# A routed expert layer: rows scattered to two places of a buffer and summed at the end, in place of scatters that add in memory

## The chip, the cores and the metric

The kernel runs on 1 core of a Trainium2 chip. A core has a matrix engine (PE, with PEld for its weight loads), a vector engine (DVE), an activation engine (ACT), GpSimd (POOL), a queue engine (SP) that issues transfers, and 16 DMA engines that serve them all. The metric is the device time of one execution in microseconds, as the median of several runs.

## The reference

The input is 32 batches of 128 rows of 128 numbers, 4096 rows in all. First comes a gated cross-attention with 16 heads, then a mixture of 8 experts of which each row uses two:

```python
x = x + jnp.tanh(g_xattn[0]) * _L0_xattn_ref(_layernorm(x), ctx_1024, ctx_1024, ...)
# _L0_ffn_ref, with x_flat = _layernorm(x) as 4096 rows:
probs = jax.nn.softmax(x_flat @ router_w + router_b, axis=-1)
top_w, top_idx = jax.lax.top_k(probs, 2)
comb = jnp.sum(top_w[..., None] * jax.nn.one_hot(top_idx, 8), axis=1)
for e in range(8):
    h = jax.nn.gelu(x_flat @ expert_up[e].T, approximate=False)
    output = output + comb[:, e:e + 1] * (h @ expert_down[e].T)
x = x + jnp.tanh(g_ffn[0]) * output
```

## The kernel before

All of x stays in SBUF as `x_all` (128 partitions x 32 batches x 128). The kernel is written engine by engine: each engine has its own program, and named semaphores order them. An instruction waits in its engine's program, and everything behind it on that engine waits too.

**Attention (to about 314 us).** 8 chunks of 4 batches. It ends by adding the attention to `x_all`. Of each finished chunk SP stores the rows to `out` (L272). DVE routes each row: it forms a record of 137 words (128 normalised numbers, 8 gate weights, the row's number) and two places, one in the region of each of its two experts in the DRAM table `records`. GpSimd sends a chunk's records there with 8 indirect DMAs of 128 rows (L381).

**Lead-in.** When the counts are known (`turns_ok`), SP writes for every expert one padding block of 384 records behind its last record (L278, 8 stores from `pad_rec`), then waits for all paddings and all sent records (L287 to L289), then loads the first block (L281). GpSimd issues three adding scatters of padding (L437).

**Expert loop.** Each expert takes its records in blocks of 384, three parts of 128 (`PARTS`); there are 25 blocks with these inputs. For a block PE does 12 matmuls up (L1120), the three transposes of the next block (L1105) and 24 matmuls down (L1129, 8 per part). ACT applies gelu (L586). DVE (`block_in`) copies the next block's weights and row numbers and its transposed rows out (L887 to L890), which lets SP load the block after that; then, per part, it waits until that part's previous scatter has landed (`added`), copies the row numbers to `ids` (L907), waits for the part's down matmuls and scales them into `y` (L909; `y` is the tile `probs` in the profile). GpSimd then scatters the part into `out` with an indirect DMA that adds to what is in memory (L449). A row has two experts, so two such additions go to one row of `out`; before an expert's first scatter GpSimd waits until the last expert's have landed (L443). After each of experts 0 to 3 DVE also splits the up weights of an expert four ahead (L874, L876).

**End.** SP waits for the last scatters (L298), and all engines meet at the end of the program (L100).

Of the kernel before, what the change touches and what calls it, by code (L numbers as in the profile page):

```python
# [23 lines left out]
F32 = mybir.dt.float32  # L24
F32R = mybir.dt.float32r
BF16 = mybir.dt.bfloat16
I32 = mybir.dt.int32
# [25 lines left out]
ID_AT = P + NE  # L53
REC = P + NE + 1
# [9 lines left out]
CONSTS = 10  # L64
FIRST, LAST = 2, NB + 2
QSCALE = float(HD) ** -0.5
# [31 lines left out]
def flamingo_block(nc, x, ctx_in, g_xattn, g_ffn, wq, bq, wk, bk, wv, bv, wo, bo, rw, rb, up, down, rec, out):  # L98
    ctx = ExitStack()
    with ctx:  # L100
# [78 lines left out]
        ids_all = sb("ids_all", [P, NB], I32)  # L179
# [5 lines left out]
        place_b = sb("place_b", [P, CH])  # L185
# [10 lines left out]
        meta_next = sb("meta_next", [P, PARTS, NE + 1])  # L196
        meta = sb("meta", [P, PARTS, NE + 1])
# [28 lines left out]
        sent = [sem("sent_even"), sem("sent_odd")]; turns_ok = sem("turns_ok"); pads_in = sem("pads_in")  # L226
# [3 lines left out]
        rows_in = sem("rows_in"); pool_went = sem("pool_went"); sp_went = sem("sp_went"); meta_now = sem("meta_now")  # L230
        dve_step = sem("dve_step"); pool_step = sem("pool_step")
# [4 lines left out]
        c_rows = ctx_in.rearrange("b s d -> s b d")  # L236


        @block.sync
        def _(sp):  # L240
# [63 lines left out]
        def _(pool):  # L304
# [8 lines left out]
            nc.gpsimd.iota(ids_all[:], pattern=[[P, NB]], base=0, channel_multiplier=1).then_inc(const_ok, 1)  # L313
# [5 lines left out]
            nc.gpsimd.iota(pad_rec[:, :, ID_AT:ID_AT + 1].bitcast(I32), pattern=[[P, PARTS], [0, 1]], base=ROWS,  # L319
                           channel_multiplier=1).then_inc(const_ok, 1)  # L320
# [51 lines left out]
            nc.gpsimd.indirect_dma_start(rec[:, :], bass.IndirectOffsetOnAxis(pad_rec[:, 0, ID_AT:REC].bitcast(U32), 0),  # L372
# [783 lines left out]
```

## Time and profile before

| what | us |
|---|---|
| median of 3 runs | 512.87 (512.83 to 514.8) |
| the profiled execution | 512.33 |
| its span, which the trace covers | 510.4 |
| attention and routing, to `turns_ok` | about 314 |
| first up matmul of the expert loop | 337.59 |
| last scatter of the expert loop starts | 503.29 |

The profile has one row per group of instructions, with the line of the kernel, the engine, what is written and what is read; "idle before" is what the engine waited for. POOL is busy 60% of the span, PE 85%, DVE 62%, ACT 60%. The time of an indirect DMA's row on POOL is the time that GpSimd is held by it; when its data has landed is told apart, in the rows on DMA issues. `w_raw` is the block that SP loads, `rows_sb` the gelu's output, `bank` a PSUM bank.

### The profile page before, as it was taken

How to read it: one execution, taken by the hardware profiler on the slowest of the kernel's cores; microseconds unless marked ns; L12 is line 12 of the kernel's file. 1: busy time of each engine (PE TensorE's matmuls, PEld its weight loads, DVE VectorE, ACT ScalarE, POOL GpSimd, SP SyncE). 2: the span in 40 equal slices, each digit the busy share in tenths (PEclk: the TensorE clock that was granted, in tenths of full speed). 3: DMA queues.
4: the chain of work that ended last, by engine and by line, in shares of the span. 5: the costliest groups of instructions: out<-in, count | busy, mean ns of one | idle time of the engine just before them, and what ended most of it. 6: DMA issues, size and time to landing. Idle time of an engine off the chain costs nothing.

```text
span 510.4 us, 14120 instructions
## 1 busy us (share of the span) xinstructions
PE 434.0 (85%) x4502; PEld 331.6 (65%) x4502; DVE 316.8 (62%) x1111; ACT 308.4 (60%) x890; POOL 305.7 (60%) x312
## 2 busy tenths in 40 slices
PE   3887899999999999999999957069978868979980
PEld 2554566666666666666666647059878868969870
DVE  3897457778788888878888968024443443334440
ACT  2777798888888888888898838014323313323330
POOL 4457724424484755828568176708677686668684
PEclk9999899999999999999999997569999999989996
DMA  4349100000010010101101022915454444535452
GB/s 134 109 127 296 48 1 2 22 3 22 14 48 6 29 37 18 48 0 33 32 17 49 9 77 83 134 41 78 59 70 59 60 54 60 77 45 69 67 61 26
DMA packets 43857, 28.34 MB, mean 56 GB/s; under 512 B 4256, under 2 KB 40736, under 8 KB 43824
## 3 DMA queue, kind: packets, MB, share of 16 engines
q0 software_dynamic: 13312, 9.68, 14.6%
q1 hardware_dynamic: 30512, 18.25, 14.2%
q8 instruction: 17, 0.28, 0.2%
q14 instruction: 16, 0.13, 0.1%
HBM read 14.26 MB, written 13.65 MB: 55 GB/s over the span
## 4 chain that ended last, share of the span: by engine, by line
PE 51%; issue 18%; DMA 11%; POOL 7%; DVE 6%; ACT 3%; POOLq 2%; SPq 0%; DVEq 0%; ACTq 0%
PE bank L1002 13%; PE bank L990 12%; PE bank L980 11%; DMA out<-probs,ids 8%; PE bank L976 6%; POOL out L449 6%; PE bank L1017 2%; DMA records<-record,places 2%; PE bank L1010 1%; POOL records L381 1%; DVE rows_sb L614 1%; PE bank L1019 1%; PE bank L1120 1%; PE bank L937 1%; POOLq L441 1%
## 5 line engine op out<-in xcount | busy, mean ns | idle before, releaser
L505 ACT ACTIVATE probs<-bank,nmax 128x128 f32<-128x128 f32 x512 | 143.8, 396 | 23.0 <-DVE nmax L652 23.0
L449 POOL DMA_INDIRECT out<-probs,ids x75 | 117.4, 1565 | 57.1 <-issue 40.9
L586 ACT ACTIVATE rows_sb<-bank 128x384 f32<-128x384 f32 x100 | 49.0, 490 | 127.8 <-PE bank L1120 125.6
L652 DVE TENSOR_REDUCE nmax<-bank 128x4 f32<-128x512 f32 x128 | 83.0, 686 | 38.0 <-PE bank L980 35.1
L381 POOL DMA_INDIRECT records<-record,places x64 | 63.4, 990 | 50.3 <-DVE places L775 34.6
L1129 PE MATMUL bank<-KT,rows_sb 128*128 128x128 f32 x600 | 74.9, 278 | 7.4 <-DVE probs L909 6.9
L528 ACT COPY probsT<-bank 128x512 f32<-128x512 f32 x128 | 75.7, 619 | 7.6 <-PE bank L990 6.0
L1129 PEld LDWEIGHTS bank<-KT,rows_sb 128*128 128x128 f32 x600 | 69.9, 192 | 10.8 <-DVE probs L909 8.7
L990 PE MATMUL bank<-ident,probs 128*128 128x128 f32 x512 | 71.0, 282 | 0.0
L990 PEld LDWEIGHTS bank<-ident,probs 128*128 128x128 f32 x512 | 55.8, 142 | 17.9 <-issue 17.9
L980 PE MATMUL bank<-Kx,Qx 32*128 32x512 f32 x384 | 61.8, 425 | 0.0
L907 DVE COPY ids<-meta 128x1 int32<-128x1 int32 x75 | 11.3, 151 | 77.1 <-DMA out<-probs,ids 76.8
L347 POOL TENSOR_TENSOR Kx<-KT,nth_mask 128x1024 fp32r<-128x1024 f32 x31 | 58.7, 1892 | 0.0
L1002 PE MATMUL bank<-probsT,columns 128*32 128x128 f32 x1024 | 54.0, 283 | 0.7 <-ACT probsT L528 0.7
L346 POOL CAST Qx<-QT 128x256 fp32r (+1 forms) x31 | 12.5, 402 | 68.3 <-PE bank L980 68.2
L1002 PE MATMUL bank<-probsT,ones_slot 128*32 128x128 f32 x1024 | 51.6, 274 | 0.0
L980 PEld LDWEIGHTS bank<-Kx,Qx 32*128 32x128 f32 x384 | 31.1, 183 | 30.0 <-issue 27.1
L1120 PE MATMUL bank<-blkT,Qx 128*128 128x384 f32 x168 | 34.4, 356 | 8.3 <-DVE blkT L890 8.2
L976 PE MATMUL bank<-causal,ident_b 128*128 128x512 bf16 x128 | 38.4, 382 | 3.5 <-ACT QT L484 1.9
L1120 PEld LDWEIGHTS bank<-blkT,Qx 128*128 128x128 f32 x168 | 30.2, 197 | 10.0 <-issue 10.0
L1002 PEld LDWEIGHTS bank<-probsT,columns 128*32 128x32 f32 x1024 | 22.8, 108 | 19.5 <-issue 16.6
L1120 PE MATMUL bank<-blkT,Kx 128*128 128x384 f32 x132 | 27.6, 362 | 6.2 <-DVE blkT L890 6.2
(159 smaller groups left out, 627.6 us busy)
## 6 DMA issues: line engine op xcount, KB each, us to landing
w_raw<-records SPq DMA_DIRECT2D x26, 205.5 KB
x_all<-in_x SPq DMA_DIRECT2D x8, 256.0 KB, 2.8
rows_sb<-in_ctx SPq DMA_DIRECT2D x8, 256.0 KB, 3.1
down_raw<-in_L_ffn_expert_down SPq DMA_DIRECT2D x1, 2048.0 KB, 16.7
out<-x_all SPq DMA_DIRECT2D x8, 256.0 KB, 2.3
records<-pad_rec SPq DMA_DIRECT2D x8, 205.5 KB, 5.9
out<-probs,ids POOLq DMA_INDIRECT x75, 3.3
records<-record,places POOLq DMA_INDIRECT x64, 2.4
```

The source lines that it names most:

```text
L347: nc.gpsimd.tensor_tensor(Kx[:, p], KT[:, :, bass.ds(b * P, P)].unsqueeze(2).to_broadcast([P, 2, HG, P]), nth_mask[:].unsqueeze(1).unsquee ...
L381: nc.gpsimd.indirect_dma_start(rec[:, :], bass.IndirectOffsetOnAxis(places[:, turn, k, j:j + 1].bitcast(U32), 0), record[:, turn, j, :], N ...
L449: nc.gpsimd.indirect_dma_start(out[:, :], bass.IndirectOffsetOnAxis(ids[:, part:part + 1].bitcast(U32), 0), y[:, part, :], None, compute_o ...
L505: e = nc.scalar.activation(probs[:, p, h], bank[g][:, (h - HG * g) * P:(h - HG * g + 1) * P], ACT.Exp, bias=nmax[:, p, h:h + 1])
L528: nc.scalar.copy(probsT[:, g % 2], bank[4 + g % 2][:]).then_inc(pT_ok[g % 2], 1)
L652: nc.vector.tensor_reduce(nmax[:, p, HG * g:HG * g + HG], bank[g][:].rearrange("p (h k) -> p h k", h=HG), AX.X, ALU.max, negate=True).then ...
L976: mm(bank[h][:], ident_b[:], causal[:].rearrange("p h k -> p (h k)"), start=True, stop=False)
L980: m = mm(bank[h][:], Qx[rows, p, q_part, 0], Kx[rows, p, k_part].rearrange("p h k -> p (h k)"), start=False, stop=(k_part == REST))
L990: m = nc.tensor.transpose(bank[4 + g % 2][:, j * P:(j + 1) * P], probs[:, p, HG * g + j], ident[:])
L1002: m = mm(bank[6][32 * j:32 * j + 32, at:at + P], values[:, c:c + 32], probsT[:, g % 2, j * P:(j + 1) * P], start=(g == 0 and at == 0), sto ...
L1120: m = mm(bank[c][:, 0:TRIO], up_parts[e % AHEAD][:, w_part, c * P:(c + 1) * P], blkT[:, r_part], start=(w_part == r_part), stop=(r_part == ...
L1129: m = mm(down_bank[part][:, 0:P], hidden[:, c, part * P:(part + 1) * P], downT[:, FC * e + c], start=(c == 0), stop=(c == FC - 1))
```

## The change

1. The scatters of the loop copy instead of add. They go to a new DRAM buffer `halves` with two rows per row of x: row 2i is for the lower of its two experts, row 2i+1 for the higher. The record gets one more word, the higher of the row's two places (`HIGH_AT`); the row number in it is doubled and kept as a float. DVE forms the target as 2i + (higher place < end of this expert's region) in one instruction. GpSimd's waits for `added` at an expert's start are gone.
2. x is no longer stored during the attention. At the end SP loads all lower halves (8 DMAs of 256 KB) once everything ahead of the last expert has landed, and all higher halves once the last scatter has; DVE adds both to `x_all`, and SP stores the 8 chunks.
3. Only two experts are padded ahead of the first load; expert e+2 is padded behind the last load of expert e, and each padding has its own semaphore.

```diff
-ID_AT = P + NE
-REC = P + NE + 1
+HIGH_AT = P + NE
+ID_AT = P + NE + 1
+REC = P + NE + 2
+PADDED_AHEAD = 2
...
+        sums = halves[0:2 * ROWS, :].rearrange("(b s h) d -> h s b d", s=P, h=2)
+        lows, highs = (t[:, LEAD].rearrange("p (b d) -> p b d", d=P) for t in (QT, KT))
...
             sp.wait_ge(const_ok, CONSTS)
-            for part in range(PARTS):
-                sp.dma_start(out[ROWS + part * P:ROWS + part * P + P, :], pad_rec[:, part, 0:P]).then_inc(rows_in, 16)
-            with sp.Fori(0, NC) as c:
-                sp.wait_ge(x1_ok, CH * c + CH)
-                sp.dma_start(out[0:ROWS, :].rearrange("(b s) d -> s b d", s=P)[:, bass.ds(c * CH, CH), :],
-                             x_all[:, bass.ds(c * CH, CH), :]).then_inc(rows_in, 16)
             sp.wait_ge(turns_ok, 1)
-            for e in range(NE):
+            def pad_expert(e):
                 at = sp.value_load(end_at[0:1, e:e + 1], min_val=e * ROOM, max_val=e * ROOM + ROWS)
-                sp.dma_start(rec[bass.ds(at, TRIO), :].rearrange("(h p) c -> p h c", p=P), pad_rec[:]).then_inc(pads_in, 16)
+                sp.dma_start(rec[bass.ds(at, TRIO), :].rearrange("(h p) c -> p h c", p=P), pad_rec[:]).then_inc(pads_in[e], 16)
+
+            for e in range(PADDED_AHEAD):
+                pad_expert(e)
...
-                    sp.wait_ge(pads_in, 16 * NE)
                     sp.wait_ge(sent[0], SENT0 + 16 * NB)
                     sp.wait_ge(sent[1], 16 * NB)
+                sp.wait_ge(pads_in[e], 16)
+                before_last = done
                 with sp.Fori(0, n) as i:
                     sp.wait_ge(meta_ok, done + i + 1)
                     load_block(i * TRIO + e * ROOM)
+                if e + PADDED_AHEAD < NE:
+                    pad_expert(e + PADDED_AHEAD)
                 done = sp.snap(done + n)
 
             sp.wait_ge(meta_ok, done + 1)
             load_block(0)
             for part in range(PARTS):
+                sp.wait_ge(added[part], before_last * 16 + ADDED0)
+            for c in range(NC):
+                sp.dma_start(lows[:, CH * c:CH * c + CH], sums[0, :, CH * c:CH * c + CH]).then_inc(low_in[c], 16)
+            for part in range(PARTS):
                 sp.wait_ge(added[part], done * 16 + ADDED0)
+            for c in range(NC):
+                sp.dma_start(highs[:, CH * c:CH * c + CH], sums[1, :, CH * c:CH * c + CH]).then_inc(high_in[c], 16)
+            for c in range(NC):
+                sp.wait_ge(final_ok, c + 1)
+                sp.dma_start(out[0:ROWS, :].rearrange("(b s) d -> s b d", s=P)[:, CH * c:CH * c + CH],
+                             x_all[:, CH * c:CH * c + CH, :]).then_inc(rows_in, 16)
+            sp.wait_ge(rows_in, 16 * NC)
...
             pool.wait_ge(turns_ok, 1)
-            pool.wait_ge(rows_in, 16 * (NC + PARTS))
             for part in range(PARTS):
                 nc.gpsimd.indirect_dma_start(
-                    out[:, :], bass.IndirectOffsetOnAxis(pad_rec[:, part, ID_AT:REC].bitcast(U32), 0),
-                    pad_rec[:, part, 0:P], None, compute_op=ALU.add).then_inc(added[part], 16)
+                    halves[:, :], bass.IndirectOffsetOnAxis(ids[:, part:part + 1].bitcast(U32), 0),
+                    pad_rec[:, part, 0:P], None).then_inc(added[part], 16)
             for e in range(NE):
                 n = pool.value_load(turns[0:1, e:e + 1], min_val=1, max_val=MOST_TURNS)
-                for part in range(1, PARTS):
-                    pool.wait_ge(added[part], done * 16 + ADDED0)
-                    pool.sem_inc(pool_went, 1)
                 with pool.Fori(0, n) as i:
                     for part in range(PARTS):
                         pool.wait_ge(y_ok[part], done + i + 2)
                         pool.sem_inc(pool_went, 1)
                         nc.gpsimd.indirect_dma_start(
-                            out[:, :], bass.IndirectOffsetOnAxis(ids[:, part:part + 1].bitcast(U32), 0),
-                            y[:, part, :], None, compute_op=ALU.add).then_inc(added[part], 16)
+                            halves[:, :], bass.IndirectOffsetOnAxis(ids[:, part:part + 1].bitcast(U32), 0),
+                            y[:, part, :], None).then_inc(added[part], 16)
...
-                        nc.vector.tensor_copy(ids[:, part:part + 1], meta[:, part, NE:NE + 1].bitcast(I32))
+                        nc.vector.scalar_tensor_tensor(ids[:, part:part + 1], meta[:, part, NE:NE + 1], float((e + 1) * ROOM),
+                                                       meta[:, part, NE + 1:NE + 2], ALU.is_lt, ALU.add)
...
+            for c in range(NC):
+                at = slice(CH * c, CH * c + CH)
+                dve.wait_ge(low_in[c], 16)
+                nc.vector.tensor_tensor(x_all[:, at], x_all[:, at], lows[:, at], ALU.add).then_inc(low_added, 1)
+            dve.wait_ge(low_added, NC)
+            for c in range(NC):
+                at = slice(CH * c, CH * c + CH)
+                dve.wait_ge(high_in[c], 16)
+                nc.vector.tensor_tensor(x_all[:, at], x_all[:, at], highs[:, at], ALU.add).then_inc(final_ok, 1)
```

Three places show how the instructions stand. A register step or a load of a register stands as ISA, REGISTER_ALU or TENSOR_LOAD; brackets name the semaphores that an instruction waits for.

SP's program at the start of the expert loop, before: the last two of eight paddings, and the loop of expert 0 (lines of the kernel before).

```order
66 L277 TENSOR_LOAD end_at
67 L277 ISA x2
68 L278 ISA
69 L278 DMA records<-pad_rec 128x3x137
70 L285 TENSOR_LOAD turns
71 L285 ISA x2
72 L290 UNCONDITIONAL_BRANCH [waits sent_odd,sent_even,pads_in]
73 L290 ISA
74 L281 ISA [waits meta_ok]
75 L281 DMA w_raw<-records 128x3x137
76 L290 REGISTER_ALU
77 L290 COMPARE_AND_BRANCH
```

The same place after the change (lines of the changed kernel): the loop of expert 0 behind the second of two paddings, and the padding of expert 2 behind it.

```order
38 L286 TENSOR_LOAD turns
39 L286 ISA x2
40 L292 UNCONDITIONAL_BRANCH [waits pads_in0,sent_odd,sent_even]
41 L292 ISA
42 L282 ISA [waits meta_ok]
43 L282 DMA w_raw<-records 128x3x138
44 L292 REGISTER_ALU
45 L292 COMPARE_AND_BRANCH
46 L275 TENSOR_LOAD end_at
47 L275 ISA x2
48 L276 ISA
49 L276 DMA records<-pad_rec 128x3x138
```

Six paddings have moved from ahead of the first load to behind the last load of experts 0 to 5, and the first load waits for one padding only.

GpSimd's program at an expert's start, before (expert 1) and after: `added1` and `added2` are the waits for the last expert's scatters.

```order
219 L441 TENSOR_LOAD turns
220 L441 ISA x2
221 L443 ISA
222 L445 UNCONDITIONAL_BRANCH [waits added1,added2]
223 L445 ISA
224 L449 DMA out<-probs,ids 4480x128 [waits y_ok0]
225 L449 DMA out<-probs,ids 4480x128 [waits y_ok1]
226 L449 DMA out<-probs,ids 4480x128 [waits y_ok2]
```

After:

```order
220 L457 TENSOR_LOAD turns
221 L457 ISA x2
222 L458 UNCONDITIONAL_BRANCH
223 L458 ISA
224 L462 DMA halves<-probs,ids 8960x128 [waits y_ok0]
225 L462 DMA halves<-probs,ids 8960x128 [waits y_ok1]
226 L462 DMA halves<-probs,ids 8960x128 [waits y_ok2]
```

The wait between two experts has gone; each scatter waits only for its own `y`.

SP's program at the end, after the change; before, the load in row 127 was followed by the wait for the last scatters and the end.

```order
127 L282 DMA w_raw<-records 128x3x138 [waits meta_ok]
128 L302 ISA
129 L304 DMA QT<-halves 128x4x128 [waits added2,added1,added0]
130 L304 DMA QT<-halves 128x4x128 x7
131 L306 ISA
132 L308 DMA KT<-halves 128x4x128 [waits added2,added1,added0]
133 L308 DMA KT<-halves 128x4x128 x7
134 L311 DMA out<-x_all 128x4x128 [waits final_ok] x8
135 L102 UNCONDITIONAL_BRANCH [waits rows_in,blk_in]
```

24 DMAs of 256 KB now stand in one queue behind the last load; the second group of eight waits for the last scatters, and each of the third for a DVE addition.

## Rows read from the trace of the kernel before

**Rows 1.** The page: its span, and part 1, busy time by engine.

```profile
span 510.4 us, 14120 instructions
...
PE 434.0 (85%) x4502; PEld 331.6 (65%) x4502; DVE 316.8 (62%) x1111; ACT 308.4 (60%) x890; POOL 305.7 (60%) x312
```

**Rows 2.** The page, part 5: GpSimd's two kinds of scatter.

```profile
L449 POOL DMA_INDIRECT out<-probs,ids x75 | 117.4, 1565 | 57.1 <-issue 40.9
...
L381 POOL DMA_INDIRECT records<-record,places x64 | 63.4, 990 | 50.3 <-DVE places L775 34.6
```

**Rows 3.** GpSimd's timeline in the loop: start, length, instruction, idle before it.

```profile
345.03 1.56 POOL L449 DMA_INDIRECT out<-probs,ids  x1 [14.66 <-DVE probs L909]
...
360.08 1.56 POOL L449 DMA_INDIRECT out<-probs,ids  x1 [0.30 <-issue]
364.63 1.56 POOL L449 DMA_INDIRECT out<-probs,ids  x1 [2.99 <-issue]
...
503.29 1.55 POOL L449 DMA_INDIRECT out<-probs,ids  x1 [0.30 <-issue]
```

**Rows 4.** Timeline of PE, the first blocks of the loop.

```profile
337.59 4.20 PE L1120 MATMUL bank<-blkT,Kx 128*128 128x384 f32 x12 [1.41 <-DVE blkT L890]
...
344.64 2.33 PE L1120 MATMUL bank<-blkT,Kx 128*128 128x384 f32 x12
...
347.14 2.84 PE L1129 MATMUL bank<-KT,rows_sb 128*128 128x128 f32 x24
...
349.74 2.33 PE L1120 MATMUL bank<-blkT,Kx 128*128 128x384 f32 x12
...
354.83 2.33 PE L1120 MATMUL bank<-blkT,Kx 128*128 128x384 f32 x12
```

**Rows 5.** Timeline of DVE and PE at the first boundary, and the last y.

```profile
357.61 0.15 DVE L907 COPY ids<-meta 128x1 int32<-128x1 int32 x1 [0.68 <-DMA out<-probs,ids]
...
361.00 2.36 PE L1120 MATMUL bank<-blkT,Kx 128*128 128x384 f32 x12 [0.83 <-DVE blkT L890]
...
501.27 0.34 DVE L909 TENSOR_SCALAR probs<-bank,meta 128x128 f32<-128x128 f32 x1
```

**Rows 6.** The chain that ended last, in order of time, in the lead-in.

```profile
323.73 8.46 DMA records<-record,places
332.61 2.56 DMA w_raw<-records
```

**Rows 7.** Stretches: busy time by engine, then PE clock, DMA share, GB/s.

```profile
42.00:44.00 2.00, 1.34 (x9) 0.78 (x8) 1.79 (x7) 2.00 (x5) 0.45 (x1) 1.00 1.04 299
...
88.00:90.00 2.00, 2.00 (x41) 1.44 (x30) 1.71 (x13) 2.00 (x9) 0.00 (x0) 1.00 0.25 74
...
319.00:321.00 2.00, 0.00 (x0) 0.00 (x0) 0.00 (x0) 0.00 (x0) 1.60 (x2) 0.50 1.21 165
...
329.00:331.00 2.00, 0.00 (x0) 0.00 (x0) 0.00 (x0) 0.00 (x0) 1.37 (x1) 0.50 1.16 81
```

**Rows 8.** The page, part 6: DMA issues, KB each, us to landing.

```profile
x_all<-in_x SPq DMA_DIRECT2D x8, 256.0 KB, 2.8
...
out<-x_all SPq DMA_DIRECT2D x8, 256.0 KB, 2.3
...
out<-probs,ids POOLq DMA_INDIRECT x75, 3.3
records<-record,places POOLq DMA_INDIRECT x64, 2.4
```

**Rows 9.** The program's end, line L100: durations in ns, first and last start.

```profile
L100 POOLq DRAIN  x1: 7862/7862/7862, 502.3 to 502.3; - x1
L100 SPq DRAIN  x1: 13/13/13, 506.8 to 506.8; - x1
```

**Rows 10.** Timeline: a GpSimd copy at the start, a 128x512 DVE operation.

```profile
5.91 0.29 POOL L369 COPY cenT<-w_raw 128x128 f32<-128x128 f32 x1 [0.42 <-DMA w_raw<-in_L_xattn_Wo]
...
306.21 0.69 DVE L716 TENSOR_TENSOR record<-cen,rstd 128x512 f32<-128x512 f32 x1
```

More of the change, by code:

```diff
@@ L63 @@
 SMALL = 16 * 8
-CONSTS = 10
+CONSTS = 11
 FIRST, LAST = 2, NB + 2
+PADDED_AHEAD = 2
 QSCALE = float(HD) ** -0.5
@@ L95, in after_loop, with flamingo_block @@
         self.base, self.n = self.start + turns * steps_per_body, 0
-def flamingo_block(nc, x, ctx_in, g_xattn, g_ffn, wq, bq, wk, bk, wv, bv, wo, bo, rw, rb, up, down, rec, out):
+def flamingo_block(nc, x, ctx_in, g_xattn, g_ffn, wq, bq, wk, bk, wv, bv, wo, bo, rw, rb, up, down, rec, halves, out):
     ctx = ExitStack()
@@ L195, in flamingo_block @@
         blkT = sb("blkT", [P, 2, TRIO], F32R)
-        meta_next = sb("meta_next", [P, PARTS, NE + 1])
-        meta = sb("meta", [P, PARTS, NE + 1])
+        meta_next = sb("meta_next", [P, PARTS, NE + 2])
+        meta = sb("meta", [P, PARTS, NE + 2])
         ids = sb("ids", [P, PARTS], I32)
@@ L225, in flamingo_block @@
         place_ps = sem("place_ps"); place_read = sem("place_read"); record_ok = sem("record_ok")
-        sent = [sem("sent_even"), sem("sent_odd")]; turns_ok = sem("turns_ok"); pads_in = sem("pads_in")
+        sent = [sem("sent_even"), sem("sent_odd")]; turns_ok = sem("turns_ok"); pads_in = [sem(f"pads_in{e}") for e in range(NE)]
         blk_in = sem("blk_in"); blk_ps = sem("blk_ps"); blkT_ok = sem("blkT_ok"); blk_lead = sem("blk_lead"); up_lead = sem("up_lead"); up_split = sem("up_split"); meta_ok = sem("meta_ok")
@@ L230, in flamingo_block @@
         rows_in = sem("rows_in"); pool_went = sem("pool_went"); sp_went = sem("sp_went"); meta_now = sem("meta_now")
+        low_in = [sem(f"low_in{c}") for c in range(NC)]; high_in = [sem(f"high_in{c}") for c in range(NC)]; low_added = sem("low_added"); final_ok = sem("final_ok")
         dve_step = sem("dve_step"); pool_step = sem("pool_step")
@@ L312, in _ @@
             nc.gpsimd.memset(ones_b[:], 1.0).then_inc(const_ok, 1)
-            nc.gpsimd.iota(ids_all[:], pattern=[[P, NB]], base=0, channel_multiplier=1).then_inc(const_ok, 1)
+            nc.gpsimd.iota(ids_all[:], pattern=[[2 * P, NB]], base=0, channel_multiplier=2,
+                           allow_small_or_imprecise_dtypes=True).then_inc(const_ok, 1)
+            nc.gpsimd.iota(ids[:], pattern=[[P, PARTS]], base=2 * ROWS, channel_multiplier=1).then_inc(const_ok, 1)
             nc.gpsimd.iota(room_at[:], pattern=[[ROOM, NE]], base=0, channel_multiplier=0,
@@ L318, in _ @@
                                     pattern=[[1, P]], channel_multiplier=-1).then_inc(const_ok, 1)
-            nc.gpsimd.iota(pad_rec[:, :, ID_AT:ID_AT + 1].bitcast(I32), pattern=[[P, PARTS], [0, 1]], base=ROWS,
-                           channel_multiplier=1).then_inc(const_ok, 1)
+            nc.gpsimd.iota(pad_rec[:, :, ID_AT:ID_AT + 1], pattern=[[2 * P, PARTS], [0, 1]], base=2 * ROWS,
+                           channel_multiplier=2, allow_small_or_imprecise_dtypes=True).then_inc(const_ok, 1)
             for m in (ident, ident_b):
@@ L371, in _ @@
             pool.wait_ge(const_ok, CONSTS)
-            nc.gpsimd.indirect_dma_start(rec[:, :], bass.IndirectOffsetOnAxis(pad_rec[:, 0, ID_AT:REC].bitcast(U32), 0),
+            nc.gpsimd.indirect_dma_start(rec[:, :], bass.IndirectOffsetOnAxis(ids[:, 0:1].bitcast(U32), 0),
                                          pad_rec[:, 0, :], None).then_inc(sent[0], SENT0)
@@ L717, in record_rows @@
                                                    ALU.mult))
-                chain.step(nc.vector.tensor_copy(record[:, turn, :, ID_AT].bitcast(I32), ids_all[:, bass.ds(c * CH, CH)]))
+                chain.step(nc.vector.tensor_copy(record[:, turn, :, ID_AT], ids_all[:, bass.ds(c * CH, CH)]))
             def route_logits(c):
@@ L770, in place_rows @@
                 chain.wait()
-                chain.step(nc.vector.tensor_reduce(place_b[:], place[:], AX.X, ALU.max))
+                place_b = record[:, turn, :, HIGH_AT]
+                chain.step(nc.vector.tensor_reduce(place_b, place[:], AX.X, ALU.max))
                 chain.step(nc.vector.tensor_reduce(place_s[:], place[:], AX.X, ALU.add))
                 chain.wait()
-                chain.step(nc.vector.tensor_tensor(places[:, turn, 0], place_s[:], place_b[:], ALU.subtract))
-                nc.vector.tensor_copy(places[:, turn, 1], place_b[:]).then_inc(record_ok, 1)
+                chain.step(nc.vector.tensor_tensor(places[:, turn, 0], place_s[:], place_b, ALU.subtract))
+                nc.vector.tensor_copy(places[:, turn, 1], place_b).then_inc(record_ok, 1)
             def step(i, j, first, chunk=None, placed=None, turn=None, sent_chunks=None, ends=False):
@@ L1150 @@
         args.append(nc.dram_tensor(f"in_{name}", a.shape, mybir.dt.from_np(a.dtype), kind="ExternalInput").ap())
-    y = nc.dram_tensor("out_0", (ROWS + TRIO, P), F32, kind="ExternalOutput").ap()
+    y = nc.dram_tensor("out_0", (ROWS, P), F32, kind="ExternalOutput").ap()
     rec = nc.dram_tensor("records", (NE * ROOM, REC), F32).ap()
-    flamingo_block(nc, *args, rec, y)
+    halves = nc.dram_tensor("halves", (2 * (ROWS + TRIO), P), F32).ap()
+    flamingo_block(nc, *args, rec, halves, y)
     r = run_bass_kernel_spmd(nc, [arrays], core_ids=[0])
-    return r.results[0]["out_0"][:ROWS].reshape(NB, P, P)
+    return r.results[0]["out_0"].reshape(NB, P, P)
```

3 lines of the change are left out of this document (1 added, 2 removed).

## The prediction, made before the change was run

> **What bounds the kernel now.** I read the page first: the span is 510.4 us and PE is busy for 85% of it [rows 1], an average over two stages that tells little. So I went by stage. Up to about 314 us the attention runs, which the change hardly touches. Then comes a lead-in to the expert loop, then 25 blocks of 384 records (75 scatters, 3 to a block), then the end.
>
> In the loop, GpSimd's timeline is the row to read. An accumulating scatter holds GpSimd for 1565 ns [rows 2], the next starts 0.30 us later, so three cost 3 x 1.86 = 5.58 us a block. At an expert's first scatter GpSimd sits idle for about 3 us (2.99 in the boundary shown; 7 such places): the scatter starts 4.55 us after the one before, not 1.86 [rows 3]. First to last start is 503.29 - 345.03 = 158.3 us. 74 pitches of 1.86 are 137.6, and 7 x 2.7 more make 156.5: GpSimd alone explains the loop. PE's timeline says what the loop could do: where GpSimd was not yet behind, the first of the 12 up matmuls of three blocks in a row start at 344.64, 349.74 and 354.83, 5.09 apart, and PE is busy from one to the next (up, three transposes, down) [rows 4]. The third is already the first block of expert 1, so PE pays nothing for a boundary. The following one starts at 361.00, late, because DVE's y waited at L907 for a landing until 357.61 [rows 5].
>
> In the lead-in, the chain of waits has the last record scatter at 323.73 taking 8.46 us to land, where the median is 2.4 [rows 6, 8]; only then does SP load the first block. Meanwhile the eight padding stores keep the DMA engines at a share of 1.16 to 1.21 [rows 7].
>
> **The change, step by step**, against the profiled execution: 512.33 us, of which 510.4 are span and 1.93 lie around it. The median of the runs is 0.54 more.
>
> *Lead-in.* Two paddings instead of eight stand ahead of the first load. They are the first that SP issues once `turns` is known (about 315), and eight kept the engines full to about 331, some 2 us each, so two are through by 320 and the queue is clear before 323.73. The last scatter then lands in the median 2.4: 8.46 - 2.4 = 6.1 us gained, all on the path, since SP, PE, DVE and ACT wait there for nothing else. First up matmul at 337.59 - 6.1 = 331.5. Bounds: 0 (the slow landing has another cause, GpSimd's three scatters right behind it) to 6.1. I take 6.1, as the full engines explain it.
>
> *Loop, GpSimd.* Plain scatters of about the same 128 rows exist: L381 takes 990 ns [rows 2]; with the same 0.30 behind it that is 3 x 1.29 = 3.9 us a block, below PE's 5.09. The boundary wait on `added` is gone. A plain scatter lands in 2.4, not 3.3 [rows 8], so DVE's wait at L907, a block later, has some 2 us to spare even for the third part. PE is then the bound: from the first up matmul 7.05 us to the second (PE's clock is at its lower level there, as now), 23 x 5.09 to the last, and 5.8 to the end of the last y (down ends 349.98 - 344.64 = 5.34 behind up, y 0.34 and a hand-over) [rows 4, 5]. That is 129.9 us; now it is 501.61 - 337.59 = 164.0. Gain 34.1. Bounds: if a plain scatter costs GpSimd as much as an accumulating one, the pitch stays 1.86 and only the boundary waits go, a gain of about 20.
>
> What the rows show here is a difference on GpSimd itself, 1565 against 990 ns for equal row counts. The Trainium skill, DMA: Bandwidth & Descriptors, section "Anatomy of one DMA", puts most of the fixed 2 us of such a DMA into the write receipt and calls descriptor generation small; by that, dropping the accumulate would shorten the landing and not GpSimd's own time, and the result would be the first rival's. The trace speaks against it, as GpSimd's own time is what spaces these scatters.
>
> *Loop, SP.* Six paddings move behind the last load of experts 0 to 5, in the same queue. Each issues one small load of `end_at`, a register step and one DMA of 384 rows; about 2 us of engine time. SP has 5.09 us between loads; DVE frees the buffer just after one block's transposes and PE comes back for the next 5.09 later, which leaves some 4 us, and a load lands in 2.56 [rows 6]. So I count nothing; with that cover gone it would be up to 1 us at each of six places, +6.
>
> *Small edits, at nothing.* The eight stores of x to `out` leave the attention stage, where the engines were at a share of 0.25 [rows 7] and nobody waited for them. One more iota on GpSimd at the start: ahead of the copy of the last weight it idles 0.42 us [rows 10]; without that cover it would be under 0.3 us, the length of that copy. `ids` becomes one DVE operation for another of the same 128x1 size (0.15 us now), at a place where DVE waits anyway [rows 5]. Records grow from 137 to 138 words.
>
> *The end.* Now it is 510.4 - 501.61 = 8.8 us: the last scatter lands about 506.6, SP is through at 506.8, and then everything waits for GpSimd's drain, which ends near 510.2 [rows 9]. After the change the last y ends at 331.5 + 129.9 = 461.4. DVE hands over parts about 2.84 / 3 = 0.95 us apart and GpSimd takes them 1.29 apart, so the third scatter starts some 0.75 later. Landing: 2.4 when plain, more beside the load of the lows; I take 3.3, the row for the accumulating one; ends 2.4 to 8.46. SP's hand-over 0.35. So the loads of the highs are issued 4.4 us behind the last y.
>
> The highs are 8 DMAs of 256 KB, 512-byte rows; the stores to `out` are 8 more. Rates for such rows: the weight load with 512-byte rows ran at 299 GB/s with full engines; a store moved 74 GB/s at a share of 0.25, again about 300 when full [rows 7]. One DMA of 256 KB is 0.87 us of that, and 2.8 us to landing as a load, 2.3 as a store [rows 8]. All share SP's one queue, and I take them as served in order: highs 8 x 0.87 = 7.0 + about 1 ahead; then the stores queue right behind, each after its DVE add (0.69 [rows 10]): 8 x 0.87 = 7.0, and 1.4 for the last to land. 16.4 us. With 0.3 to the end, since GpSimd's drain of some 7 us has then passed: 4.4 + 16.4 + 0.3 = 21.1, a loss of 12.3.
>
> The lows cost nothing: SP issues them when the last block has been taken over, about 7.5 us ahead of the last y; 2.1 MB at 300 GB/s take 7 and land at about 463.3, and eight adds of 0.69 are through by 467, before the first high (about 468.6). Without that cover they would cost 7.
>
> For the last scatter beside that load the nearest row is the one that landed in 8.46 beside full engines. The Trainium skill, HBM Reference, section "Latency", gives an access 0.2 us on average and 2 at high load; an estimate from it is 1.8 more than 2.4, which would move the sum by 1 us.
>
> **Sum:** -6.1 - 34.1 + 12.3 = -27.9. 512.33 - 27.9 = 484.4 for a profiled execution, 485 for the median.
>
> **The rivals.**
> (1) *The plain scatter holds GpSimd as long as before.* First scatter 345.03 - 6.1 = 338.9, 74 x 1.86 later the last, 476.6, + 3.3 + 0.35 + 16.4 + 0.3 + 1.93 = 498.9, about 499.4 as a median. For it: L449 and L381 differ also in table width and source. Against: rows 2. 0.08.
> (2) *Another wait fills the loop:* a load behind a padding, or L907 waiting for a landing; 0.5 us a block or more: 485 + 12 = 497. Against: in the three blocks at 5.09 loads and accumulating scatters ran beside each other. 0.10.
> (3) *The lead-in stays:* 491. 0.08.
> (4) *Slower than before, by the end alone:* lows, highs and stores, 6.3 MB in one queue, run far below 300 GB/s. They start about 454; to end past 513 (slower by 0.5%, about what a measurement of this kernel can tell from no change) they would have to run at 6.29 MB / 56 us, below 113 GB/s. For it: full engines moved as little as 81 GB/s in the lead-in [rows 7], and the halves are read with every second row left out. Against: those were rows of 548 bytes and adding scatters, and plain 512-byte rows ran at 300. At 110 GB/s: 516. 0.05.
>
> **Chances.** Forecast 0.69 (478 to 493), rivals 0.08, 0.10, 0.08, 0.05. Range 477 to 498: it holds the forecast and rivals 2 and 3, its lower end is a last landing of 2.4 and an end some 5 us shorter where stores overlap loads; rivals 1 and 4 are left out. Faster by over 0.5%: 0.93; within 0.5%: 0.02 (rival 4 near its point of decision); slower: 0.05.
>
> **What would show it.** Last record scatter lands in 2 to 3 us and the first up matmul stands near 331.5; scatters to `halves` take about 1 us on GpSimd and its idle time ends with DVE's y; up matmuls 5.1 us apart, boundaries included; last y near 461; then some 20 us with only DMA and DVE adds. Wrong if the scatters still take 1.56, if PE waits for a load behind a padding, or if the DMA share is full at far below 300 GB/s at the end.

## The result, and the profile after

The changed kernel took a median of 485.92 us (484.87 to 489.06, 5 runs) beside 514.14 (512.83 to 516.15, 5 runs) for the kernel before on the same chip: ratio 0.9466 [0.9441, 0.9491]. Forecast: 485.0. Its profiled execution was the slowest of the five, 489.06 us with a span of 487.3, so sizes are also read from a second profile of the same kernel (run after_again below, 486.43 and 484.2).

The stages in us. The kernel before is the execution of [rows 1]; its `turns`, the counts that start the lead-in, are written at 314.01, and its last y ends at 501.61.

```profile
314.01 0.16 DVE L869 TENSOR_SCALAR turns<-turns_i 1x8 int32<-1x8 int32 x1
```

| stage | before | after | after_again | forecast change | measured change |
|---|---|---|---|---|---|
| start to `turns` | 314.01 | 314.97 | 313.42 | 0 | +1.0 / -0.6 |
| `turns` to first up matmul | 23.58 | 18.30 | 17.82 | -6.1 | -5.3 / -5.8 |
| first up matmul to end of last y | 164.02 | 133.65 | 133.69 | -34.1 | -30.4 / -30.3 |
| end of last y to end | 8.79 | 20.38 | 19.27 | +12.3 | +11.6 / +10.5 |

The page of the changed kernel: span, busy time, queue rows (packets, MB, share of 16 engines), the two kinds of scatter. In all rows of the changed kernel `QT<-halves` are the loads of the lows (the lower halves) and `KT<-halves` those of the highs.

```profile
span 487.3 us, 14089 instructions
...
PE 425.7 (87%) x4502; PEld 329.2 (68%) x4502; DVE 328.1 (67%) x1127; ACT 308.5 (63%) x890; POOL 259.5 (53%) x313
...
q0 software_dynamic: 4576, 9.71, 5.7%
...
PE 78%; DVE 6%; DMA 5%; ACT 3%; issue 3%; POOL 2%; SPq 1%; POOLq 0%; DVEq 0%; ACTq 0%
...
L462 POOL DMA_INDIRECT halves<-probs,ids x75 | 72.6, 967 | 68.0 <-DVE probs L924 51.9
...
L398 POOL DMA_INDIRECT records<-record,places x64 | 63.8, 996 | 50.5 <-DVE places L789 34.8
```

Against [rows 1, 2]: a loop scatter holds GpSimd for 967 ns instead of 1565, hardly differing from a record scatter (996), and its idle time is now mostly ended by DVE's y (51.9 of 68.0 us), not by "issue". The fourth row is part 4, the chain that ended last: 78% of it is PE. The same queue row of the kernel before:

```profile
q0 software_dynamic: 13312, 9.68, 14.6%
```

The same bytes went out in 13312 packets and take 4576 now. 65 scatters are plain in both kernels and 78 changed kind: if a plain one makes n packets, 143 of them make 4576, so n = 32, and an adding one made (13312 - 65 x 32) / 78 = 144. Two runs below fit this: add_kept, with 75 adding scatters, shows 12976 packets (68 x 32 + 75 x 144), and pads_ahead_adding, with 3, shows 4912.

The chain of waits in the lead-in (start, us, what), which answers to [rows 6]: the last record scatter lands in 2.56 where it took 8.46.

```profile
324.84 2.56 DMA records<-record,places
...
327.81 3.05 DMA w_raw<-records
```

PE's timeline: start, length, instruction, idle before it.

```profile
333.27 4.20 PE L1144 MATMUL bank<-blkT,Kx 128*128 128x384 f32 x12 [1.41 <-DVE blkT L904]
...
337.91 3.52 PE L1153 MATMUL bank<-KT,rows_sb 128*128 128x128 f32 x24
341.18 2.34 PE L1144 MATMUL bank<-blkT,Kx 128*128 128x384 f32 x12
...
458.36 2.33 PE L1144 MATMUL bank<-blkT,Qx 128*128 128x384 f32 x12
460.85 2.84 PE L1153 MATMUL bank<-KT,rows_sb 128*128 128x128 f32 x24
```

Here L1144 is up and L1153 down. From the second up matmul to the last is (458.36 - 341.18) / 23 = 5.095 us a block with all seven expert boundaries in it; [rows 4, 5] had 5.09 for three blocks and then a late one. Only the first interval is longer, 7.91 us against 7.05 before. GpSimd's timeline, in the loop and in its last block:

```profile
361.61 0.96 POOL L462 DMA_INDIRECT halves<-probs,ids  x1 [1.61 <-DVE probs L924]
362.87 0.96 POOL L462 DMA_INDIRECT halves<-probs,ids  x1 [0.30 <-issue]
...
366.71 0.96 POOL L462 DMA_INDIRECT halves<-probs,ids  x1 [1.61 <-DVE probs L924]
...
465.83 0.96 POOL L462 DMA_INDIRECT halves<-probs,ids  x1 [3.96 <-DVE probs L924]
467.31 1.04 POOL L462 DMA_INDIRECT halves<-probs,ids  x1 [0.53 <-DVE probs L924]
468.66 1.50 POOL L462 DMA_INDIRECT halves<-probs,ids  x1 [0.30 <-issue]
```

Scatters stand 1.26 apart and GpSimd idles 1.61 us ahead of each block: it has become the engine that waits, where [rows 3] showed it spacing the loop. In the last block it waits 3.96 us for a late y. DVE's timeline says why (L921 forms `ids`, L924 is y, L932 adds the lows); its first row is from the middle of the loop, the others are the last block:

```profile
382.47 0.16 DVE L921 SCALAR_TENSOR_TENSOR ids<-meta 128x1 int32<-128x1 f32 x1 [0.77 <-DMA halves<-probs,ids]
...
464.62 0.16 DVE L921 SCALAR_TENSOR_TENSOR ids<-meta 128x1 int32<-128x1 f32 x1 [2.26 <-DMA halves<-probs,ids]
...
466.10 0.16 DVE L921 SCALAR_TENSOR_TENSOR ids<-meta 128x1 int32<-128x1 f32 x1 [1.06 <-DMA halves<-probs,ids]
...
466.58 0.34 DVE L924 TENSOR_SCALAR probs<-bank,meta 128x128 f32<-128x128 f32 x1
466.85 4.89 DVE L932 TENSOR_TENSOR x_all<-x_all,QT 128x512 f32<-128x512 f32 x8
```

DVE waits 2.26 and 1.06 us for scatters of the block before to land, so the last y ends at 466.92, 8.56 us behind its up matmul (458.36) and not 5.8. The first of those scatters stands in the chain that ended last, with 6.21 us from its start to its landing, where the median of the loop's scatters is 2.5:

```profile
458.39 6.21 DMA halves<-probs,ids
```

The row at 382.47 shows that DVE had no time in hand there: in most blocks the third part's `ids` waits for the scatter of the block before (L921 waits 24 times in all, 20.0 us), which PE doesn't feel. SP's queue has the loads of the lows (L304) out since 456.82, then the highs (L308) and the stores (L311):

```profile
456.82 7.22 SPq L304 DMA_DIRECT2D QT<-halves  x8
471.51 5.04 SPq L308 DMA_DIRECT2D KT<-halves  x8
476.59 7.07 SPq L311 DMA_DIRECT2D out<-x_all  x8
```

Stretches of two us with the columns of [rows 7] (the last three are PE's granted clock, DMA share, GB/s):

```profile
337.00:339.00 2.00, 2.00 (x11) 1.90 (x10) 0.41 (x2) 0.53 (x2) 0.00 (x0) 0.50 0.00 0
339.00:341.00 2.00, 2.00 (x18) 2.00 (x18) 1.61 (x7) 0.00 (x0) 0.05 (x1) 0.92 0.42 100
...
458.00:460.00 2.00, 2.00 (x15) 2.00 (x14) 0.52 (x3) 0.81 (x2) 1.31 (x2) 1.00 0.97 267
...
462.00:464.00 2.00, 1.70 (x16) 1.50 (x14) 0.36 (x1) 0.00 (x0) 0.00 (x0) 1.00 1.13 349
...
480.00:482.00 2.00, 0.00 (x0) 0.00 (x0) 1.57 (x3) 0.00 (x0) 0.00 (x0) 0.50 1.15 346
```

The engines are full or nearly so while the lows are loaded (458 to 466: a share of 0.80 to 1.13, 198 to 349 GB/s) and full again at the end (474 to 482: 1.06 to 1.19, 294 to 346 GB/s). The first two rows are the first block: PE's granted clock was at 0.50 (1.2 GHz) until about 339, a good part of the 24 down matmuls, so they took 3.52 us instead of 2.84. In the kernel before, the stretch in which these begin (342.04) already had 0.79:

```profile
341.00:343.00 2.00, 2.00 (x15) 1.90 (x14) 0.32 (x2) 0.85 (x2) 0.00 (x0) 0.79 0.00 0
```

### The profile page after: what moved, and what is told of

The parts are those of the page before. It is cut to its first block, busy times and chain, and to the rows that moved or that the text cites. A ratio compares the mean times of both kernels' runs of the same rounds, so it can differ in the third digit from the quotient of the medians.

```text
span 487.3 us, 14089 instructions
## 1 busy us (share of the span) xinstructions
PE 425.7 (87%) x4502; PEld 329.2 (68%) x4502; DVE 328.1 (67%) x1127; ACT 308.5 (63%) x890; POOL 259.5 (53%) x313
## 3 DMA queue, kind: packets, MB, share of 16 engines
q0 software_dynamic: 4576, 9.71, 5.7%
## 4 chain that ended last, share of the span: by engine, by line
PE 78%; DVE 6%; DMA 5%; ACT 3%; issue 3%; POOL 2%; SPq 1%; POOLq 0%; DVEq 0%; ACTq 0%
PE bank L1026 14%; PE bank L1014 13%; PE bank L1153 13%; PE bank L1004 11%; PE bank L1144 11%; PE bank L1000 6%; PE bank L1129 2%; PE bank L1041 2%; DMA halves<-probs,ids 2%; PE bank L1034 2%; POOL records L398 1%; DMA KT<-halves 1%; DVE rows_sb L627 1%; PE bank L1043 1%; PE bank L961 1%
## 5 line engine op out<-in xcount | busy, mean ns | idle before, releaser
L462 POOL DMA_INDIRECT halves<-probs,ids x75 | 72.6, 967 | 68.0 <-DVE probs L924 51.9
L1153 PE MATMUL bank<-KT,rows_sb 128*128 128x128 f32 x600 | 71.8, 277 | 0.0
L1153 PEld LDWEIGHTS bank<-KT,rows_sb 128*128 128x128 f32 x600 | 69.7, 194 | 0.0
L901 DVE COPY meta_next<-w_raw 128x30 f32<-128x30 f32 x26 | 4.8, 185 | 41.6 <-PE bank L1129 41.4
L1144 PE MATMUL bank<-blkT,Qx 128*128 128x384 f32 x168 | 32.6, 344 | 0.0
L1026 PEld LDWEIGHTS bank<-probsT,ones_slot 128*32 128x32 f32 x1024 | 30.8, 111 | 0.0
L670 DVE RECIPROCAL rden<-bank 128x128 f32<-128x128 f32 x32 | 30.3, 948 | 0.0
```

The lines of the kernel that those rows point to most:

```text
L462: nc.gpsimd.indirect_dma_start(halves[:, :], bass.IndirectOffsetOnAxis(ids[:, part:part + 1].bitcast(U32), 0), y[:, part, :], None).then_i ...
L1026: m = mm(bank[6][32 * j:32 * j + 32, at:at + P], values[:, c:c + 32], probsT[:, g % 2, j * P:(j + 1) * P], start=(g == 0 and at == 0), sto ...
L1144: m = mm(bank[c][:, 0:TRIO], up_parts[e % AHEAD][:, w_part, c * P:(c + 1) * P], blkT[:, r_part], start=(w_part == r_part), stop=(r_part == ...
L1153: m = mm(down_bank[part][:, 0:P], hidden[:, c, part * P:(part + 1) * P], downT[:, FC * e + c], start=(c == 0), stop=(c == FC - 1))
```

## The experiments

Each is an edit of the changed kernel unless said otherwise. The theory to be tested: the gain comes from the plain scatter's shorter hold of GpSimd, with smaller parts for the boundary waits and the paddings, and it ends in the DMA volume at the end.

**First group** (the kernel before: 512.82 us, 11 runs).

*after_again*, no edit.

> The changed kernel once more, unaltered, as the one that the others of this group are compared with. 484.9 to 486.1 us, as four of its five first executions; the profiled one of those took 489.1 with its first up matmul about 1 us late and the first block's gap 7.9 us in place of 7.05. If that was chance, this profile shows 7.05 and a span near 484; if it belongs to the change, it shows 7.9 again.

Measured 485.92 (485.05 to 486.88), 0.9473 [0.9446, 0.9499]. This and its stages in the table above show the time to be stable. The kernel before varies more from group to group: the changed kernel is 28.2 us faster in the result, 26.9 here and 25.2 in the third group.

*add_kept*: the loop's scatters add again, to a buffer zeroed during the attention by 24 more stores; no boundary waits.

```diff
                             halves[:, :], bass.IndirectOffsetOnAxis(ids[:, part:part + 1].bitcast(U32), 0),
-                            y[:, part, :], None).then_inc(added[part], 16)
+                            y[:, part, :], None, compute_op=ALU.add).then_inc(added[part], 16)
```

> The changed kernel with one thing undone: the scatters of the loop add to halves again (which 24 extra stores, during the attention, fill with zeros), without the waits between experts. Theory (an adding scatter holds GpSimd for 1.56 us, so 3 x 1.86 = 5.58 us a block bound the loop): the last scatter starts 74 x 1.86 = 137.6 us after the first, 10 us later than in the changed kernel, and lands 0.8 later: 496 to 498 us. Rival (the waits between experts were what cost, the kind of scatter does not matter): 486 us.

Measured 504.91 (503.99 to 505.18), 0.9837 [0.9803, 0.9871]: 19.0 us more than after_again, about 7 more than expected. GpSimd's timeline, the first scatter and three near the end:

```profile
338.76 1.60 POOL L466 DMA_INDIRECT halves<-probs,ids  x1 [10.27 <-DVE probs L928]
...
477.31 1.55 POOL L466 DMA_INDIRECT halves<-probs,ids  x1 [1.89 <-DVE probs L928]
...
482.01 1.91 POOL L466 DMA_INDIRECT halves<-probs,ids  x1 [0.30 <-DVE probs L928]
484.22 1.55 POOL L466 DMA_INDIRECT halves<-probs,ids  x1 [0.30 <-issue]
```

Same table, same offsets, same rows, and 1.55 instead of 0.96: the price is that of adding. First to last start is 145.46 us, 127.11 in after_again and 158.26 in the kernel before [rows 3]. The 12.8 us to the kernel before I put to the boundary waits, which there make seven intervals of 4.35 to 4.97; the table differs too, and that was not tried apart. It is not the 74 x 1.86 = 137.6 that I had expected: 13 of the 74 intervals are longer than 2.0 us, 7.7 us more than 1.86 each in all, most of them behind a y that itself waited for a landing. So of the 18.35 us more than in after_again, GpSimd's hold alone gives 10.5 (137.6 - 127.1), an estimate, and the rest is mostly such waits; the adding scatters also land later (median 3.6 us, 2.3 in after_again).

*waits_back*: GpSimd's waits at an expert's start return for two of the three parts.

```diff
+                for part in range(1, PARTS):
+                    pool.wait_ge(added[part], done * 16 + ADDED0)
+                    pool.sem_inc(pool_went, 1)
```

> The changed kernel with the other thing undone: plain scatters, but GpSimd waits again at each expert's start until the scatters of parts 1 and 2 have landed. Theory (with plain scatters GpSimd has 1.3 us to spare in a block, and a third scatter that starts 2.5 us behind the first lands 2.5 later, just when the next block's first y comes): 0 to 0.5 us at each of 7 places, and PE has slack for that, so 486 to 488 us. Rival (the boundary wait costs the 2.7 us a piece that it did before): 486 + 19 = 505 us.

Measured 486.96 (486.43 to 488.14), 0.9495 [0.9469, 0.952]: 1.0 us more. The waits are there in GpSimd's timeline and hardly reach PE's:

```profile
418.10 0.97 POOL L465 DMA_INDIRECT halves<-probs,ids  x1 [4.57 <-issue]
...
429.16 0.96 POOL L465 DMA_INDIRECT halves<-probs,ids  x1 [3.13 <-issue]
```

```profile
415.10 2.33 PE L1147 MATMUL bank<-blkT,Kx 128*128 128x384 f32 x12
420.19 2.33 PE L1147 MATMUL bank<-blkT,Qx 128*128 128x384 f32 x12
426.20 2.36 PE L1147 MATMUL bank<-blkT,Qx 128*128 128x384 f32 x12 [0.67 <-DVE blkT L907]
```

GpSimd idles 2.66 to 4.57 us at all seven boundaries (of the 4.57, after_again has 3.05 at the same place without any such wait); of PE's intervals behind the first only this one is not about 5.1 but 6.01. With a scatter of 0.96, GpSimd has slack to make up for a wait; with 1.55 it had next to none. So removing the waits and removing the addition are not two terms to be added.

*pads_ahead*: all eight paddings ahead of the first load again.

```diff
-PADDED_AHEAD = 2
+PADDED_AHEAD = 8
```

> The changed kernel with all eight paddings ahead of the first load again, each still with its own semaphore. Theory (the paddings fill the DMA engines, and the last record scatters land late behind them): that scatter lands in about 8 us again and the kernel takes 5 to 6 us more, 491 to 492 us. Rival (the three adding padding scatters of GpSimd made it late, and these are plain now): 486 us.

Measured 489.92 (487.47 to 492.76), 0.9557 [0.9519, 0.9595]: 4.0 us more. The chain's piece and a stretch beside it:

```profile
324.87 5.67 DMA records<-record,places
```

```profile
323.00:325.00 2.00, 0.00 (x0) 0.00 (x0) 0.00 (x0) 0.00 (x0) 1.39 (x3) 0.50 1.21 177
```

Full engines stretch the landing, from 2.3 (after_again) and 2.56 (after) to 5.67, but not to the 8.46 of [rows 6].

**Second group** (the kernel before: 511.01 us, 17 runs). The open points were what the paddings alone do, why the last y is late, and whether the end could be shorter.

*pads_only*: the kernel before with part 3 of the change and nothing else.

```diff
-            for e in range(NE):
+            for e in range(2):
+                pad_expert(e)
...
-                    sp.wait_ge(pads_in, 16 * NE)
...
+                sp.wait_ge(pads_in[e], 16)
...
+                if e + 2 < NE:
+                    pad_expert(e + 2)
```

> The kernel before with part 3 of the change alone: two paddings ahead of the first load, the others behind the last load of the expert two before, own semaphores; the scatters still add, the waits between experts and the early stores of x stay. Theory (paddings and the three adding padding scatters of GpSimd together fill the DMA engines; without six of the paddings there is room for both): the last record scatter lands in 2.4 to 3.5 us, first up matmul 5 to 6 us sooner, 512.8 - 5.5 = 507.3, from 506.5 to 508.5. Rival (the adding scatters alone delay it, as the run with eight paddings and plain padding scatters was 5.67 and not 8.46): it lands in about 5, 3 us gained, 510.

Measured 507.58 (506.38 to 510.58, 12 runs), 0.9937 [0.9912, 0.9962], which is 1.9 to 4.5 us less. In its profile the last record scatter lands in 2.29 us and the first up matmul stands 17.17 behind `turns` instead of 23.58, so that one execution shows the 6 us of the forecast and the medians 3.4.

*lows_paced* and *lows_triples*: the loads of the lows two, or three, at a time.

```diff
             for c in range(NC):
+                if c >= 2:
+                    sp.wait_ge(low_in[c - 2], 16)
                 sp.dma_start(lows[:, CH * c:CH * c + CH], sums[0, :, CH * c:CH * c + CH]).then_inc(low_in[c], 16)
```

> The changed kernel, with SP loading the lows two at a time: from the third on it waits until the one two before has landed. Theory (2 MB of loads queued at once keep the DMA engines full, so the scatters of the last two blocks land late, DVE waits for them at L921, and the last y is 3 us late): the last y comes at about 5.8 us behind its up matmuls, as in any other block, against 8.9; the lows take some 12 us in place of 9 and end about when the last scatter has landed, 1 us late: 1 to 2.5 us less, 483.5 to 485. Rival (the late y has another cause): 486 or more, since only the loads get slower.

> As with two at a time, but three: some 9.5 us for the lows. Theory: less of the delay goes (the engines are nearly full again), but the loads are through before the last scatter lands: last y 1 to 2 us sooner, 484 to 485. Rival: 486.

Measured 485.15 (484.12 to 486.27), 0.9494 [0.9458, 0.9531], and 484.8 (483.82 to 486.51), 0.9489 [0.9451, 0.9526]. The last y does come sooner, 6.3 us behind its up matmul in both instead of 8.56 and 8.88, but the times can't be told from the changed kernel's.

*stores_on_act*: ACT issues the eight stores at the end, so they don't queue behind the highs on SP.

```diff
-            for c in range(NC):
-                sp.wait_ge(final_ok, c + 1)
...
+            for c in range(NC):
+                act.wait_ge(final_ok, c + 1)
```

> The changed kernel with the eight stores at the end issued from ACT's queue in place of SP's. Theory (the end is set by 4.2 MB through DMA engines that are full from the first load of the highs to the last store, whatever queue they stand in): 485 to 486.5, no change. Rival (one queue serves them in order, so stores stand behind all the loads; in two queues they would overlap): the first stores land before the last highs, 2 us or more less, 484 or below.

Measured 485.8 (484.94 to 486.85), 0.951 [0.9474, 0.9547]: no change. The stretches say why; the engines are full from 470 to the end (a share of 1.01 to 1.15), so what is left there is volume, not a queue:

```profile
470.00:472.00 2.00, 0.00 (x0) 0.00 (x0) 1.37 (x2) 0.00 (x0) 0.00 (x0) 0.50 1.01 280
...
478.00:480.00 2.00, 0.00 (x0) 0.00 (x0) 0.71 (x2) 0.00 (x0) 0.00 (x0) 0.50 1.15 344
```

**Third group** (the kernel before: 510.61 us, 11 runs). Does pacing gain anything when timed beside the changed kernel, what is it worth to load the lows early, and where do the 8.46 us come from?

*after_third* (no edit) and *triples_again* (as lows_triples).

> The changed kernel, unaltered, on the chip of this group, as what the other three are compared with: 485 to 486.5 us.

> The lows three at a time once more, now beside the changed kernel on the same chip. Theory (2 us of the last y's delay go and nothing takes their place): 1 to 2 us less than the changed kernel. Rival (the difference seen before was one of chips): no difference, within 0.5 us.

Measured 485.45 (484.2 to 486.79), 0.9505 [0.9475, 0.9535], and 485.85 (483.69 to 487.75), 0.951 [0.9476, 0.9544]: no difference, so pacing is worth nothing in time. DVE's and GpSimd's timelines of triples_again show where the sooner y went:

```profile
461.51 0.34 DVE L926 TENSOR_SCALAR probs<-bank,meta 128x128 f32<-128x128 f32 x1
461.77 4.97 DVE L934 TENSOR_TENSOR x_all<-x_all,QT 128x512 f32<-128x512 f32 x8
```

```profile
461.39 0.95 POOL L464 DMA_INDIRECT halves<-probs,ids  x1 [2.13 <-DVE probs L926]
462.65 1.24 POOL L464 DMA_INDIRECT halves<-probs,ids  x1 [0.30 <-issue]
464.19 1.49 POOL L464 DMA_INDIRECT halves<-probs,ids  x1 [0.30 <-issue]
```

The last y ends at 461.85, but GpSimd's three scatters run one behind another, two of them stretched, so the last starts 2.3 us behind that y (after: 1.7; after_again: 1.1) and the highs are issued at 467.02. From the last up matmul to that issue it is 11.3 us, 12.0 in after_third and 12.3 in after_again (13.2 in after): of some 2.5 us gained at the y, 0.7 to 1.0 is left against those two, too little to time.

*lows_late*: the lows are loaded only behind the last scatter, ahead of the highs.

```diff
-                sp.wait_ge(added[part], before_last * 16 + ADDED0)
+                sp.wait_ge(added[part], done * 16 + ADDED0)
...
-            for part in range(PARTS):
-                sp.wait_ge(added[part], done * 16 + ADDED0)
```

> The changed kernel with the lows loaded only after the last scatter has landed, right ahead of the highs. Theory (the end is DMA volume at about 300 GB/s, and the early lows hide 7 us of it at the price of 3 us of delay to the last scatters): the last y comes 5.8 us behind its up matmuls, the end is 7 us longer: 4 us more than the changed kernel, 489 to 491. Rival (the early loads cost as much as they hide): 486.

Measured 490.68 (488.98 to 493.46), 0.9601 [0.9567, 0.9635]: 5.2 more than after_third, where 4 were expected, and inside the 489 to 491. PE's last up matmul, DVE's last y and SP's queue:

```profile
457.40 2.33 PE L1142 MATMUL bank<-blkT,Qx 128*128 128x384 f32 x12
```

```profile
462.78 0.35 DVE L922 TENSOR_SCALAR probs<-bank,meta 128x128 f32<-128x128 f32 x1 [0.41 <-PE bank L1151]
```

```profile
467.35 5.63 SPq L304 DMA_DIRECT2D QT<-halves  x8
473.02 7.08 SPq L306 DMA_DIRECT2D KT<-halves  x8
```

With nothing loading beside it, the last y waits for PE and ends 5.73 us behind its up matmul: the forecast's 5.8. The transfer of the lows then stands bare, and costs more than the wait that it had caused.

*pads_ahead_adding*: eight paddings ahead, and the three padding scatters of GpSimd add, as in the kernel before (zeros, to rows that are not read and that one more store fills with zeros).

```diff
-PADDED_AHEAD = 2
+PADDED_AHEAD = 8
...
-                    pad_rec[:, part, 0:P], None).then_inc(added[part], 16)
+                    pad_rec[:, part, 0:P], None, compute_op=ALU.add).then_inc(added[part], 16)
```

> The changed kernel with all eight paddings ahead of the first load, as in the earlier run, and GpSimd's three padding scatters adding again (to rows that one extra store, during the attention, fills with zeros). Theory (the last record scatter landed in 8.46 us in the kernel before because of both): it lands in about 8 us, against 5.67 with plain ones: 2 to 3 us more than the 4 that the paddings alone cost, 491.5 to 493. Rival (the 8.46 was one execution's chance): 490, as with plain ones.

Measured 489.14 (487.39 to 490.6), 0.9572 [0.954, 0.9605]; the landing:

```profile
323.34 5.24 DMA records<-record,places
```

Theory fallen: the adding paddings behind the last record scatter don't stretch its landing further. The 8.46 of the kernel before stays unexplained. The trace adds that its paddings were slow as well: they landed in 5.9 us (median), 4.6 here, and its engines were full to 331 at as little as 81 GB/s [rows 7], where here the share falls to 0.47 in 327 to 329. What is left are the chance of one execution and the record's 137 words instead of 138; the two were not tried apart.

## Why the prediction was right, point by point

The total was right to 1 us in the median, by the mechanism that the prediction named; two of its steps failed, the cover of the lows and the time that DVE has in hand, and the lead-in was sized too large. That the sum came so close is in part luck, as errors of opposite sign met in it (last paragraph of this section).

- **Plain scatters make PE the bound of the loop: shown.** 967 ns against 1565, a pitch of 1.26 against the forecast 1.29, 5.095 us a block with the boundaries in it. add_kept gives the kind of scatter 19.0 us of the total and rules out rival 1 and any difference of table or source, which it leaves alone. Some 10.5 us of that are GpSimd's hold alone, an estimate from the pitches; the split was not tried. By the reading of the Trainium skill (DMA: Bandwidth & Descriptors, "Anatomy of one DMA") that the prediction weighed, GpSimd's own time should have stayed; the runs decide against it here, with 0.96 and 1.55 us for the same rows to the same table. The landing got shorter too, 2.3 against 3.6 us.
- **Boundary waits: gone, but not a term of their own.** 12.8 us while the scatters add (as far as add_kept and the kernel before tell it), 1.0 once they don't.
- **The lead-in: right in place, too large in size.** Forecast -6.1, profiles -5.3 and -5.8, and pads_only 6.4 in its profile. But the forecast had taken the 8.46 us of one execution for the rule: with eight paddings back the same landing takes 5.2 to 5.7, and in medians part 3 is worth 4.0 (pads_ahead) or 3.4 [1.9, 4.5] (pads_only). Rival 3 falls.
- **The step that missed: "The lows cost nothing".** The loop came out 3.8 us longer than the 129.9 of the forecast. 2.8 (after; 3.1 in after_again) are the last y, 8.56 (8.88) behind its up matmul where 5.8 was forecast: the lows load at full engines just when the scatters of the block before have to land (6.21 us instead of 2.5), DVE waits for those at L921, and nothing else is left to hide it. lows_late takes the load away from there and the wait goes with it (5.73). The prediction had thought of contention for the last scatter only, not for the block before. The remaining 0.9 (0.6) is the first block, 7.91 (7.63) instead of 7.05, in which PE's clock stayed at 0.50 longer than it had in the kernel before. In the other runs of the changed kernel this interval is anything from 6.63 (lows_paced) to 7.67 (lows_triples), two runs with the same code up to there, so it looks like chance and not like a cost of the change.
- **"Some 2 us to spare even for the third part": failed, without a price in the loop.** The third part's `ids` waits for a landing in most blocks, often some 0.8 us (382.47 above). PE keeps to 5.09 all the same, but nothing was left over for a landing that is 3 us late.
- **Loading the lows early is still right**: they cost about 3 us there, and the whole was 5.2 longer where lows_late puts them.
- **The end: right to 1 to 2 us.** Last y to issue of the highs 4.59 (3.40) against 4.4; from there to the end 15.79 (15.87) against 16.7. Two sets of eight 256 KB transfers at full engines; stores_on_act shows that the queue that issues them doesn't matter. Rival 4 falls by its rate, 294 to 346 GB/s at the end where it needed less than 113. (Its 516 us at 110 GB/s don't come out of its own sum, which gives about 514.)
- **Rival 2, another wait in the loop: not there.** The 23 intervals behind the first take 117.18 us in PE's timeline, and 23 x 5.09 are 117.07; the six paddings behind the loads cost nothing that it shows.

In profiled times: forecast 484.4, after_again 486.43. The 2.0 between them are +3.8 (loop), +0.3 (lead-in), -1.8 (end), -0.6 (attention) and +0.3 around the span. So a loop 3.8 us too long was for the most part made up by an end and an attention that were shorter than forecast; neither was foreseen.

## What to carry to other kernels

Before asking what an indirect scatter transfers, look at what it holds its engine for: of the 19 us that adding cost here, the engine's row alone explains more than half and waits for landings most of the rest, and adding in memory can be worth replacing by a copy and a later sum. When a transfer is moved "under" the tail of a loop, look for small transfers in flight on which that tail waits, as full DMA engines delayed their landing by 3 us and more here. And two removed waits or costs on one engine are not to be added up: once the first had given it slack, the second was worth 1.0 us and not 12.8.

## What the runs showed of the hardware that was not expected

- An adding scatter of 128 rows of 512 bytes makes 144 packets, a plain one 32 (the packets of before, after, add_kept and pads_ahead_adding all fit).
- A small scatter's landing goes from 2.3 us to between 5.2 and 5.7 beside full DMA engines (6.21 beside the lows, 8.46 once), about 3 us or more on top. The prediction's estimate from the Trainium skill, HBM Reference, section "Latency", was 1.8 more.
- A scatter that holds GpSimd for 0.96 us elsewhere took 1.24 to 1.50 in several places where DVE was busy with 128x512 operations of two SBUF inputs (after: 468.66; triples_again: 462.65 and 464.19), and in lows_late, where no such operation ran beside it, 0.96 throughout the last block. The Trainium skill, GPSIMD Engine Reference, section "Specifications", has GpSimd share its SBUF interfaces with VectorE, in contention with instructions of two SBUF inputs. The traces agree in part only: in after_again two scatters beside the same additions took 0.95 and 0.96. What tells them apart is open.
- GpSimd idles 3.35 us (after) and 3.05 us (after_again) ahead of its 46th scatter, the first of the sixth expert, at 419.37 and 416.77, and no row explains it; the other runs with plain scatters have 2.31 to 4.57 there. PE's pitch in after and after_again doesn't show it.
